# One contiguous DMA per weight block, and a second raw buffer for the later wide units

**Trace summary.** The page is one execution under the profiler, slowest core; times in us unless marked ns, Lnnn a source line. Parts: engine busy times, 40 slices in busy tenths (PEclk is TensorE's granted clock), DMA queues, the critical chain, the costliest instruction groups (busy, mean ns, idle before and its releaser), DMA issues.

```text
span 446.4 us, 8308 instructions; the slowest of 8 cores (427.0 to 446.4 us)
## 1 busy us (share of the span) xinstructions
PE 409.4 (92%) x3170; PEld 356.0 (80%) x3170; DVE 253.2 (57%) x501; ACT 245.0 (55%) x458; POOL 130.3 (29%) x136
## 2 busy tenths in 40 slices
PE   6889999998999998999999859975899999999997
PEld 5768987887997775879888758874778889888897
DVE  6787688666755559364445344425445527566753
ACT  2685745655867446476355335442455635567562
POOL 3653223721133005071433240430416401111210
PEclk9798999999999999999999969999799999999999
DMA  6865113050253203112631715447132201131001
GB/s 170 247 181 149 48 35 84 0 103 17 97 71 95 70 1 80 39 55 66 102 79 12 162 43 123 64 58 97 41 81 77 61 2 47 49 95 49 0 1 48
DMA packets 28742, 32.41 MB, mean 73 GB/s; under 512 B 2144, under 2 KB 24480, under 8 KB 28704
## 3 DMA queue, kind: packets, MB, share of 16 engines
q1 hardware_dynamic: 28704, 31.89, 29.9%
HBM read 30.31 MB, written 0.52 MB: 69 GB/s over the span
## 4 chain that ended last, share of the span: by engine, by line
PE 53%; issue 17%; DMA 10%; DVE 8%; POOL 6%; ACT 3%; SPq 2%; POOLq 0%; ACTq 0%; DVEq 0%
PE bank L495 25%; PE bank L740 5%; DMA kv_bias<-in_wide_bias_v 5%; PE bank L900 4%; PE bank L641 3%; PE bank L882 3%; PE bank L611 3%; DMA chain_raw<-in_wide_o 2%; DMA early_store<-in_ctxT 2%; POOL kv_lo L1733 2%; POOL probs_wide L1776 2%; PE bank L860 2%; DVE x_norm L1347 2%; PE bank L795 2%; PE bank L479 1%
## 5 line engine op out<-in xcount | busy, mean ns | idle before, releaser
L1776 POOL TENSOR_TENSOR probs_wide<-exp_wide,inv_sum 128x256 f32<-128x256 f32 x32 | 21.5, 672 | 122.1 <-DVE inv_sum L1591 122.1
L1733 POOL TENSOR_TENSOR kv_lo<-kv_raw,kv_hi 128x1024 fp32r<-128x1024 f32 x16 | 38.2, 2388 | 54.4 <-ACT kv_hi L1006 54.2
L1304 DVE TENSOR_TENSOR chain_lo<-chain_raw,chain_hi 128x1024 fp32r<-128x1024 f32 x28 | 43.4, 1559 | 17.8 <-ACT chain_hi L1000 17.8
L495 PE MATMUL bank<-xT_hi,chain_hi 128*128 128x256 f32 (+1 forms) x148 | 39.1, 346 | 4.0 <-DVE chain_lo L1304 3.2
L1204 ACT ACTIVATE q_wide<-bank,columns 128x512 f32<-128x512 f32 x32 | 21.9, 686 | 37.4 <-PE bank L495 37.2
L495 PE MATMUL bank<-xT_lo,chain_hi 128*128 128x256 f32 (+1 forms) x148 | 37.3, 334 | 0.2 <-DVE xT_lo L1361 0.2
L495 PE MATMUL bank<-kv_hi,cT_hi 128*128 128x256 f32 x128 | 29.4, 312 | 8.3 <-DVE late_store L1318 6.2
L495 PE MATMUL bank<-xT_hi,chain_lo 128*128 128x256 f32 (+1 forms) x148 | 36.8, 330 | 0.0
L1000 ACT ACTIVATE chain_hi<-chain_raw 128x1024 fp32r<-128x1024 f32 x28 | 29.2, 1051 | 11.4 <-DMA chain_raw<-in_L_wk 7.2
L1579 DVE TENSOR_REDUCE row_max<-bank 128x4 f32<-128x260 f32 x32 | 13.6, 425 | 37.8 <-PE bank L860 37.8
L1712 POOL TENSOR_TENSOR rstd<-rstd,minus_half 128x2 f32<-128x2 f32 x14 | 10.2, 729 | 71.6 <-DVE rstd L1340 71.6
(11 more groups left out here) (196 smaller groups left out, 1120.1 us busy)
## 6 DMA issues: line engine op xcount, KB each, us to landing
kv_raw<-in_wide_k SPq DMA_DIRECT2D x16, 256.0 KB, 2.5
kv_raw<-in_wide_v SPq DMA_DIRECT2D x16, 256.0 KB, 3.0
chain_raw<-in_mlp_w SPq DMA_DIRECT2D x8, 512.0 KB, 3.9
chain_raw<-in_wide_q SPq DMA_DIRECT2D x8, 512.0 KB, 5.3
chain_raw<-in_wide_o SPq DMA_DIRECT2D x8, 512.0 KB, 5.5
kv_shift<-in_wide_bv SPq DMA_DIRECT2D x16, 128.0 KB, 4.9
kv_bias<-in_wide_bias_v SPq DMA_DIRECT2D x16, 128.0 KB, 7.0
v_there<-v_here SPq DMA_DIRECT2D x8, 128.0 KB, 4.3
```

What stands on the lines that cost most here:

```text
L495: mm = pe.matmul(to, stationary(left, k), moving(right, k), start=(n == 0 and k == 0), stop=(n == len(parts) - 1 and k == depth - 1))
L1304: nc.vector.tensor_tensor(chain_lo[:, at, :], chain_raw[:, b % CHAIN_RAW, :], chain_hi[:, at, :].bitcast(F32), ALU.subtract).then_inc(chai ...
L1733: nc.gpsimd.tensor_tensor(kv_lo[:, at, :], kv_raw[:, u % KV_RAW, :], kv_hi[:, at, :].bitcast(F32), ALU.subtract).then_inc(kv_low, 1)
L1776: nc.gpsimd.tensor_tensor(probs_wide[:, h % 2, :, :], exp_wide[:, h % 2, :, 0:SEQ], inv, ALU.mult).then_inc(w_normed, 1)
```

**Starting point.**

| | us |
|---|---|
| median of 3 runs | 449.16 |
| the three runs | 443.36, 474.33, 449.16 |
| span of the profiled execution, core 2 (the slowest) | 446.4 |
| span of core 0 (the quickest) in that execution | 427.0 |
| TensorE busy, core 2 | 409.4 (92%) |
| VectorE, ScalarE, GpSimd busy, core 2 | 253.2, 245.0, 130.3 |
| DMA queue of the loads: share of 16 engines | 29.9% |

**Task.**

```python
x = L0(x, ctx, mask)      # narrow attention, 16 heads of 16
x = L1(x, ctx, mask)      # narrow attention and an MLP of 1024
x = L2(x, ctx)            # channel attention
# L3: two wide attentions, then an MLP
def cross_attention(q_in, kv, wq, bq, wk, bk, wv, bv, wo, bo, bias_k, bias_v):
    qh = (q_in @ wq + bq).reshape(b, q_len, 16, 128)
    kh = (kv @ wk + bk).reshape(b, t, 16, 128)
    vh = (kv @ wv + bv).reshape(b, t, 16, 128)
    kh = concatenate([kh, bias_k])   # one learned key and value more
    vh = concatenate([vh, bias_v])
    weights = softmax(einsum('bqhk,bthk->bhqt', qh, kh) / sqrt(128))
    return einsum('bhqt,bthk->bqhk', weights, vh) @ wo + bo
```

**Change tried.** The host lays every weight block out as its tile stands in SBUF, so that each partition's part is one contiguous piece of 4 KB (chain block) or 6 KB (wide unit: key and value weights, and the two rows already repeated for all partitions). Each block is one DMA. From unit 6 on, wide units alternate between two raw buffers and are loaded two units ahead; the second buffer lies over `c` and `c_norm`, which are no longer read by then. The wait for the values' reading moves from the load to the subtraction of the two rows on GpSimd.

```diff
-KV_RAW, KV_SLOTS = 1, 2
+KV_SLOTS = 2
+KV_BLOCK = BLOCK + 2 * 2 * WHD
+KV_ALONE = 6
...
-        c, c_norm = sbuf("c", [P, TILES, D]), sbuf("c_norm", [P, TILES, D])
+        contexts = sbuf("contexts", [P, 2, TILES, D])
+        c, c_norm = contexts[:, 0], contexts[:, 1]
...
+        def raw_slot(u):
+            return 0 if u < KV_ALONE else u % 2
+        def raw_of(u):
+            return contexts[:].rearrange("p a t d -> p (a t d)")[:, 0:KV_BLOCK] if raw_slot(u) else kv_raw[:, :]
+        def raw_loads(u):
+            return sum(raw_slot(e) == raw_slot(u) for e in range(u + 1))
...
             def load_chain(b):
                 wait_count(sp, chain_low, b - CHAIN_RAW + 1)
-                layer, m, *i = CHAIN[b]
-                to, loaded = chain_part(chain_raw, b), chain_loaded[b % CHAIN_RAW]
-                if layer in ("L0", "L1"):
-                    for half, one in enumerate(m):
-                        sp.dma_start(to[:, :, half * D:(half + 1) * D],
-                                     a[f"{layer}_w{one}"].rearrange("(k p) n -> p k n", p=P)).then_inc(loaded, 16)
-                elif m in ("w1", "q"):
...
+                sp.dma_start(chain_raw[:, b % CHAIN_RAW, :], a["chain"][b]).then_inc(chain_loaded[b % CHAIN_RAW], 16)
...
             def load_kv(u):
-                n, pair, slot = u // (KV_UNITS // 2), u % (KV_UNITS // 2), u % KV_SLOTS
-                wait_count(sp, kv_low, u - KV_RAW + 1)
-                wait_count(sp, value_read, 2 * (u - KV_SLOTS + 1))
-                cols = slice(pair * 2 * WHD, (pair + 1) * 2 * WHD)
-                for i, m in enumerate("kv"):
-                    to = kv_raw[:, u % KV_RAW, i * TOK:(i + 1) * TOK].rearrange("p (k n) -> p k n", k=KT)
-                    source = a[f"wide{n}_{m}"].rearrange("(k p) n -> p k n", p=P)
-                    sp.dma_start(to, source[:, :, cols]).then_inc(kv_loaded, 16)
-                for to, name in ((kv_shift, "bv"), (kv_bias, "bias_v")):
-                    row = a[f"wide{n}_{name}"][cols].rearrange("(a n) -> a n", a=1)
-                    sp.dma_start(to[:, slot, :], row.broadcast_to([P, 2 * WHD])).then_inc(kv_loaded, 16)
+                if raw_slot(u) and u < KV_ALONE + 2:
+                    sp.wait_ge(front_full[0], front_use(0, "value") + 1)
+                    sp.wait_ge(front_full[1], front_use(1, "value") + 1)
+                else:
+                    before = u - 1 if u <= KV_ALONE else u - 2
+                    wait_count(sp, kv_low, before + 1)
+                    wait_count(sp, kv_shifted, before + 1)
+                sp.dma_start(raw_of(u), a["kv"][u]).then_inc(kv_loaded[raw_slot(u)], 16)
...
-                    elif kind == "kv" and b + KV_RAW < KV_UNITS:
-                        load_kv(b + KV_RAW)
+                    elif kind == "kv":
+                        for u in (b + 1,) if b + 1 < KV_ALONE else (b + 1, b + 2) if b + 1 == KV_ALONE else (b + 2,):
+                            if u < KV_UNITS:
+                                load_kv(u)
...
             def shift_and_learned_key(u):
                 n, pair, slot = u // (KV_UNITS // 2), u % (KV_UNITS // 2), u % KV_SLOTS
-                pool.wait_ge(kv_loaded, 64 * (u + 1))
-                nc.gpsimd.tensor_tensor(kv_shift[:, slot, :], kv_shift[:, slot, :], kv_bias[:, slot, :],
-                                        ALU.subtract).then_inc(kv_shifted, 1)
+                wait_count(pool, value_read, 2 * (u - KV_SLOTS + 1))
+                nc.gpsimd.tensor_tensor(kv_shift[:, slot, :], raw_of(u)[:, BLOCK:BLOCK + 2 * WHD],
+                                        raw_of(u)[:, BLOCK + 2 * WHD:], ALU.subtract).then_inc(kv_shifted, 1)
```

More of the change, by code:

```diff
@@ L222, in cross_attention_stack @@
         ident = sbuf("ident", [P, P])
-        x, c = sbuf("x", [P, TILES, D]), sbuf("c", [P, TILES, D])
-        x_norm, c_norm = sbuf("x_norm", [P, TILES, D]), sbuf("c_norm", [P, TILES, D])
+        x, x_norm = sbuf("x", [P, TILES, D]), sbuf("x_norm", [P, TILES, D])
+        contexts = sbuf("contexts", [P, 2, TILES, D])
+        c, c_norm = contexts[:, 0], contexts[:, 1]
         xT = sbuf("xT", [P, KT, TOK])
@@ L227, in cross_attention_stack @@
         cT_hi, cT_lo = sbuf("cT_hi", [P, KT, TOK], F32R), sbuf("cT_lo", [P, KT, TOK], F32R)
-        chain_raw, kv_raw = sbuf("chain_raw", [P, CHAIN_RAW, BLOCK]), sbuf("kv_raw", [P, KV_RAW, BLOCK])
+        chain_raw, kv_raw = sbuf("chain_raw", [P, CHAIN_RAW, BLOCK]), sbuf("kv_raw", [P, KV_BLOCK])
         chain_hi, chain_lo = (sbuf(f"chain_{part}", [P, CHAIN_SLOTS, BLOCK], F32R) for part in ("hi", "lo"))
         kv_hi, kv_lo = (sbuf(f"kv_{part}", [P, KV_SLOTS, BLOCK], F32R) for part in ("hi", "lo"))
-        kv_shift, kv_bias = sbuf("kv_shift", [P, KV_SLOTS, 2 * WHD]), sbuf("kv_bias", [P, KV_SLOTS, 2 * WHD])
+        kv_shift = sbuf("kv_shift", [P, KV_SLOTS, 2 * WHD])
         columns, rows = sbuf("columns", [P, COLUMN_COUNT]), sbuf("rows", [P, len(ROWS), D])
@@ L329, in cross_attention_stack @@
         chain_loaded = [sem(f"chain_loaded{i}") for i in range(CHAIN_RAW)]
-        kv_loaded = sem("kv_loaded")
+        kv_loaded = [sem(f"kv_loaded{i}") for i in range(2)]
         chain_high, chain_low, kv_high, kv_low, kv_shifted, learned_key = (sem(s) for s in (
@@ L403, in load_chain @@
                 wait_count(sp, chain_low, b - CHAIN_RAW + 1)
-                layer, m, *i = CHAIN[b]
-                to, loaded = chain_part(chain_raw, b), chain_loaded[b % CHAIN_RAW]
-                if layer in ("L0", "L1"):
-                    for half, one in enumerate(m):
-                        sp.dma_start(to[:, :, half * D:(half + 1) * D],
-                                     a[f"{layer}_w{one}"].rearrange("(k p) n -> p k n", p=P)).then_inc(loaded, 16)
-                elif m in ("w1", "q"):
-                    source = a[f"{layer}_{m}"].rearrange("(k p) n -> p k n", p=P)
-                    sp.dma_start(to, source[:, :, i[0] * TOK:(i[0] + 1) * TOK]).then_inc(loaded, 16)
-                else:
-                    source = a[f"{layer}_{m}"].rearrange("(f p) n -> p f n", p=P)
-                    sp.dma_start(to, source[:, 4 * i[0]:4 * i[0] + 4, :]).then_inc(loaded, 16)
@@ L417, in load_kv @@
-            def load_kv(u):
-                n, pair, slot = u // (KV_UNITS // 2), u % (KV_UNITS // 2), u % KV_SLOTS
-                wait_count(sp, kv_low, u - KV_RAW + 1)
-                wait_count(sp, value_read, 2 * (u - KV_SLOTS + 1))
-                cols = slice(pair * 2 * WHD, (pair + 1) * 2 * WHD)
-                for i, m in enumerate("kv"):
-                    to = kv_raw[:, u % KV_RAW, i * TOK:(i + 1) * TOK].rearrange("p (k n) -> p k n", k=KT)
-                    source = a[f"wide{n}_{m}"].rearrange("(k p) n -> p k n", p=P)
-                    sp.dma_start(to, source[:, :, cols]).then_inc(kv_loaded, 16)
-                for to, name in ((kv_shift, "bv"), (kv_bias, "bias_v")):
-                    row = a[f"wide{n}_{name}"][cols].rearrange("(a n) -> a n", a=1)
-                    sp.dma_start(to[:, slot, :], row.broadcast_to([P, 2 * WHD])).then_inc(kv_loaded, 16)
+                sp.dma_start(chain_raw[:, b % CHAIN_RAW, :], a["chain"][b]).then_inc(chain_loaded[b % CHAIN_RAW], 16)
@@ new lines, in load_kv @@
+            def load_kv(u):
+                if raw_slot(u) and u < KV_ALONE + 2:
+                    sp.wait_ge(front_full[0], front_use(0, "value") + 1)
+                    sp.wait_ge(front_full[1], front_use(1, "value") + 1)
+                else:
+                    before = u - 1 if u <= KV_ALONE else u - 2
+                    wait_count(sp, kv_low, before + 1)
+                    wait_count(sp, kv_shifted, before + 1)
+                sp.dma_start(raw_of(u), a["kv"][u]).then_inc(kv_loaded[raw_slot(u)], 16)
@@ L452, in _ @@
             sp.dma_start(fold_in[:], a["channel_lo"]).then_inc(channel_loaded, 16)
-            sp.dma_start(rows[:].rearrange("p r d -> p (r d)"),
-                         a["rows"].rearrange("(a n) -> a n", a=1).broadcast_to([P, len(ROWS) * D])).then_inc(rows_loaded, 16)
+            sp.dma_start(rows[:].rearrange("p r d -> p (r d)"), a["rows"]).then_inc(rows_loaded, 16)
             sp.dma_start(x[:], a["x"].rearrange("(t p) d -> p t d", p=P)).then_inc(x_loaded, 16)
@@ L994, in chain_high_part @@
             def chain_high_part(b):
-                loads = 2 if CHAIN[b][0] in ("L0", "L1") else 1
-                earlier = sum(2 if CHAIN[e][0] in ("L0", "L1") else 1 for e in range(b % CHAIN_RAW, b, CHAIN_RAW))
-                act.wait_ge(chain_loaded[b % CHAIN_RAW], 16 * (earlier + loads))
+                act.wait_ge(chain_loaded[b % CHAIN_RAW], 16 * (b // CHAIN_RAW + 1))
                 if b >= CHAIN_SLOTS:
@@ L1003, in kv_high_part @@
             def kv_high_part(u):
-                act.wait_ge(kv_loaded, 64 * (u + 1))
+                act.wait_ge(kv_loaded[raw_slot(u)], 16 * raw_loads(u))
                 wait_count(act, kv_full, PIECES * (u - KV_SLOTS + 1))
```

(34 more changed lines are left out.)

**Forecast.** The prediction took the kernel to be bound by TensorE, except where weights arrive late. It summed 446.4 - 18.4 - 1.5 + 2 = 428.5 us for the profiled run and said 430 us for the median, range 421 to 443 us.

**Effect.** Run time went down by 2.8%.

The changed kernel took 431.27 us (median of 4 runs) beside 446.26 us for the kernel before on the same chip. The ratio is 0.9717, with a 95% interval of 0.967 to 0.9764: 2.8% faster. The spans of the eight cores, 427.0 to 446.4 us before, now lie between 424.9 and 429.0 us. The quickest span fell by 2.1 us, the slowest by 17.4 us.

What follows compares the result with a forecast made beforehand.

Steps and rivals of the forecast that it cites:

- The late wide units cost the slowest core 18.4 us: Wide stages, 240 to 263 and 280 to 334 us: core 2's missing matmuls at core 0's pace, 6.1 and 12.3 us.
- The granted clock: Same stretches on core 2: the clock it lost (0.93 and 0.94 granted) was counted inside the 18.4 us.
- the sharing out of the gain: Wide units: the change removes three of four DMAs per unit, small packets and two broadcasts, and issues loads earlier from unit 8.
- a landing of even 12 us was to be hidden: Wide units from unit 8 on: each load issued one unit earlier, so a landing of even 12 us is hidden.
- 1 to 2 us gained at the start by larger packets: Kernel start: the awaited load (9.81 us) shares its queue; larger packets may give 1 to 2 us, 1.5 in the sum.
- 2 us of waits kept in the wide stages: Units up to 7 still load one ahead and eight cores read together, so some 2 us of waits stay.
- The strongest other side: Eight cores share memory; the 768 KB block delays chain blocks another 4 us at two places; near 452 us, no separate chance.

Runs made afterwards that it cites:

- run 186: Not a label of a run: by 40 us the slowest core of the changed kernel had run 186 matmuls, instead of 190 before the change.

**Why the prediction was right in its time, and wrong about which part paid.**

The main cause of the gain is the source of two rows. Before the change each wide unit's two bias rows came from DRAM as 128 reads of one 1 KB row, by two broadcast DMAs at the end of the unit's four. On the slowest core the last of them landed 7.0 to 11.8 us after its issue between 240 and 320 us, ScalarE waited for it for 21.1 us in all, and the span of a core grew with that wait: 427.0 us where it was 1.0 us, 446.4 us where it was 21.1 us. With nothing changed but these rows, repeated by the host in DRAM for all 128 partitions, the old kernel took 433.33 us against 449.51 us (ratio 0.9681, 0.9604 to 0.9759). The whole change gave 0.9717 (0.967 to 0.9764).

The stretch in which units came late shows the same on all eight cores of each profiled execution. Matmuls run from 180 to 334 us (every core runs 3170 in its whole span):

| kernel | lowest core | median | highest core |
|---|---|---|---|
| before the change | 1075 | 1136.5 | 1236 |
| before, the second buffer alone added | 1149 | 1174 | 1189 |
| all laid out but the rows, one buffer | 1176 | 1189.5 | 1199 |
| all laid out but the rows, two buffers | 1177 | 1203 | 1211 |
| all laid out, one buffer | 1202 | 1225 | 1234 |
| before, the two rows alone laid out | 1203 | 1228.5 | 1237 |
| the changed kernel | 1204 | 1231.5 | 1237 |

The rows alone bring the median core 92 matmuls, to within 3 of the changed kernel.

Point by point:

- **The late wide units cost the slowest core 18.4 us, worked out from its missing matmuls beside the quickest core: right.** The span of the slowest core fell by 17.4 us, from 446.4 to 429.0 us, and the slowest core now runs 184 matmuls from 240 to 263 us and 402 from 280 to 334 us, where it ran 132 and 320. Setting two cores of one execution side by side gave the price before anything was changed. The granted clock, 0.93 and 0.94 in these stretches, came back to 1.00, as assumed.
- **The step that failed is the sharing out of the gain: it was put down to fewer DMAs, larger packets, no broadcasts and the earlier issue together.** That the time came out all the same is in part luck: the change took all of these away at once, so the sum didn't depend on which of them cost the time. The small packets and the four DMAs were not what cost the time: with the rows alone replaced all 28,742 packets stayed, and so did the gain. Laying out everything but the rows, with one buffer, gave 439.42 us (0.9826, 0.9744 to 0.9908): something, but about half of what the rows gave alone. The two don't add: with the rows alone the ratio is 0.9681, with all laid out and one buffer 0.9688. Both shorten the same wait, ScalarE's for the unit (21.1 us before, 7.6 us with all but the rows laid out, none on the slowest core with the rows alone).
- **From unit 8 on, a landing of even 12 us was to be hidden by issuing each load one unit earlier: true of the unit, not of the kernel.** With the second buffer alone the kernel took 443.25 us (0.9887). The units were there in time, but the chain block issued behind the rows took 12.29 us to land, and ScalarE waited 9.05 us for that instead. With the weights laid out and the rows broadcast, one buffer gave 0.9826 and two gave 0.983; with the rows laid out too, one buffer gave 0.9688 and the whole change 0.9717, whose intervals overlap. No run shows a gain in time of the second buffer once the weights are laid out; in the table above it is 13.5 matmuls on the median core with the rows broadcast and 6.5 with them laid out. In the run with everything laid out and one buffer a unit lands in 4.4 us, and ScalarE's waits for units come to 1.8 us on the slowest core and to at most 3.8 us on any.
- **1 to 2 us gained at the start by larger packets: nothing came on the slowest core, and no run shows this term.** The first load that the chain waits for ended at 16.81 us instead of 15.97 us, and by 40 us the slowest core had run 186 matmuls instead of 190. Over the eight cores these counts run from 173 to 206 before and from 186 to 217 after, so the start differs more between cores than between the kernels, and a small gain there is neither shown nor excluded.
- **2 us of waits kept in the wide stages: nearer to 1 us.** The chain block issued at 247 us takes 5.94 us to land, and ScalarE waits 1.16 us for it. This term and the one for the start (1.5 us in the sum) nearly cancel, so the total that came out tests neither.
- **The strongest other side, that a 768 KB block lands no sooner than four DMAs did and holds the chain blocks behind it up, didn't come.** Such a block lands in 4.5 to 5.0 us (medians of the two buffers). But the mechanism it named, a transfer in front that delays the chain blocks in the one queue, was real: it was the rows that did it.

The Trainium skill, in the page "DMA: Bandwidth & Descriptors", section "Queues, rings and completion order", says that each DMA engine consumes the descriptors of one ring in order, though a later one may finish its write before an earlier one. The traces fit that order: with the second buffer alone and the rows broadcast, the chain block was issued 0.47 us after the second row and took 12.29 us to land, while in the changed kernel the block at the same place landed in 5.94 us. The Trainium skill advises in the same page, section "Rules for kernel authors", issuing a transfer early and waiting for it late. Here that moved the wait to the next transfer of the queue and gained 1.1% (the second buffer alone), where curing the slow transfer gained 3.2% (the rows alone).

**What to carry to other kernels.**

When a wait ends on a DMA, look at which DMA of the group lands last, and at the GB/s that the busy engines move meanwhile: here 34 GB/s at 87% busy was a slow transfer, and not too many bytes. A small row broadcast from DRAM to all partitions may cost more than the large weights beside it (7.0 us to landing here, beside 2.5 and 3.0 us); let the host repeat it if it is loaded often. A prefetch hid the slow transfer here only from its own consumer: what was issued behind it in the same queue inherited the delay, so cure the slow transfer first.

**What the runs showed of the hardware that was not expected.**

A broadcast DMA of 128 KB from one 1 KB row landed in 3.2 to 4.2 us on core 0 from 227 to 304 us, and in 7.0 to 11.8 us on core 2 from 240 to 320 us, with the same program. By each core's own time, core 0 and then core 5 issued this row first (at 227.6 and 229.0 us, the other six from 230.1 to 231.7 us); from 224 to 316 us it landed after a median of 3.5 and 3.9 us on these two and of 5.4 to 9.0 us on the six. Cores 2 and 3 themselves saw 3.4 to 4.7 us from 319 to 344 us, when the cores had drifted apart. That would fit reads of one row that slow each other when several cores make them at once, but no run tested this, and why the repeated reads are slow stays open. With the rows laid out the same transfer took 2.9 to 4.1 us on core 2 from 240 to 320 us.
